# Three sums of weights moved from VectorE to GpSimd, and a new order of the passage from attention to the feed-forward stage

**Profiler page.** How to read it: one execution, slowest core, us unless ns; L and a number is a source line. 1 busy time by engine, 2 the same in 40 slices (tenths; PEclk the granted TensorE clock), 3 DMA queues, 4 the chain that set the end, 5 groups by cost and what they waited for, 6 DMA issues and landing times.

```text
span 506.0 us, 6338 instructions
## 1 busy us (share of the span) xinstructions
PE 467.6 (92%) x2202; PEld 224.9 (44%) x2202; DVE 351.4 (69%) x517; ACT 250.5 (49%) x330; POOL 245.9 (49%) x263
## 2 busy tenths in 40 slices
PE   8969999999999999999529999985999999998997
PEld 5625388444444444444104444431444444443444
DVE  1756898754899879998897676776552677765323
ACT  3566968425466453486130666674440566665000
POOL 0000004267766564777532579959522377777000
PEclk9989999999999999999778999998899999998999
DMA  8993023934677975858267000004187000000111
GB/s 282 421 369 139 0 85 104 289 66 84 114 198 167 223 137 116 182 125 151 42 114 117 3 0 2 0 0 74 46 178 141 21 1 0 1 1 0 43 62 63
DMA packets 89902, 52.64 MB, mean 104 GB/s; under 512 B 81552, under 2 KB 82064, under 8 KB 88464
## 3 DMA queue, kind: packets, MB, share of 16 engines
q1 hardware_dynamic: 89584, 52.10, 40.5%
q10 hardware_dynamic: 288, 0.16, 0.1%
HBM read 28.13 MB, written 4.19 MB: 64 GB/s over the span
## 4 chain that ended last, share of the span: by engine, by line
PE 39%; POOL 19%; DVE 14%; ACT 11%; issue 8%; DMA 5%; SPq 2%; DVEq 0%; ACTq 0%; POOLq 0%
PE psum L1575 16%; PE psum L1521 9%; PE psum L1506 6%; POOL work L735 5%; POOL v_region L725 4%; PE psum L1468 4%; DMA v_region<-in_wo 3%; POOL g_region L725 2%; POOL x_rows L668 2%; DVE g_region L1206 2%; ACT g_region L762 2%; DVE work L1305 2%; ACT work L806 2%; DVE work L1302 2%; ACT g_region L901 2%
## 5 line engine op out<-in xcount | busy, mean ns | idle before, releaser
L1541 PE MATMUL psum<-v_region,g_region 128*128 128x512 f16 x544 | 123.6, 379 | 2.9 <-ACT work L909 1.5
L1521 PE MATMUL psum<-v_region,work 128*128 (+1 forms) x384 | 88.5, 389 | 16.4 <-DMA work<-spare 10.4
L1541 PEld LDWEIGHTS psum<-v_region,g_region 128*128 128x128 f16 x544 | 52.8, 98 | 68.3 <-issue 2.1
L1506 PE MATMUL psum<-g_region,work 128*128 (+1 forms) x360 | 80.0, 379 | 1.1 <-DMA work<-x_parts 1.1
L1521 PEld LDWEIGHTS psum<-v_region,work 128*128 128x128 f16 x384 | 38.2, 100 | 64.8 <-issue 11.6
L1575 PE MATMUL psum<-g_region,v_region 128*128 128x512 f16 (+1 forms) x246 | 56.6, 361 | 0.0
L1506 PEld LDWEIGHTS psum<-g_region,work 128*128 128x128 f16 x360 | 35.1, 98 | 43.9 <-DMA work<-x_parts 1.6
L651 POOL TENSOR_TENSOR spare<-work,spare 128x1024 f16<-128x1024 f32 x16 | 35.0, 2188 | 24.1 <-ACT spare L836 24.1
L1575 PE MATMUL psum<-g_region 128*128 128x512 f16 x128 | 39.5, 416 | 7.5 <-issue 7.5
L735 POOL TENSOR_TENSOR work<-work 128x512 f32<-128x512 f32 x22 | 27.9, 1269 | 27.1 <-ACT work L917 27.1
L1327 DVE TENSOR_TENSOR work<-work,psum 128x512 f32<-128x512 f32 x22 | 15.1, 689 | 35.5 <-POOL work L735 35.5
(11 more groups left out here) (143 smaller groups left out, 797.0 us busy)
## 6 DMA issues: line engine op xcount, KB each, us to landing
work<-in_wffn SPq DMA_DIRECT2D x15, 512.0 KB, 4.3
x_res<-in_wq SPq DMA_DIRECT2D x4, 1024.0 KB, 16.2
out<-spare SPq DMA_DIRECT2D x15, 256.0 KB, 2.0
g_region<-in_wkcq SPq DMA_DIRECT2D x4, 768.0 KB, 15.3
v_region<-in_wo SPq DMA_DIRECT2D x3, 1024.0 KB, 15.2
x_res<-in_x SPq DMA_DIRECT2D x3, 1024.0 KB, 5.3
g_region<-in_wqr SPq DMA_DIRECT2D x4, 384.0 KB, 14.2
g_region<-in_wkckv SPq DMA_DIRECT2D x1, 1024.0 KB, 7.2
```

Source lines behind the costliest of these rows:

```text
L1506: last = nc.tensor.matmul(scores_ps(k)[:, n * 512:(n + 1) * 512], xt[:, m, sx, c, :], g_at(sy, c, b, n), start=c == 0 and sx + sy == 0, st ...
L1521: last = nc.tensor.matmul(out_ps(k), pt[:, m, sx, q, :], v_at(q, sy, b), start=q == 0 and sx + sy == 0, stop=q == PAIRS - 1 and sx == 1)
L1541: last = nc.tensor.matmul(ps, blocks(w, c), operand(o, sx, c), start=begin and c == 0 and (sx, w) == terms[0], stop=end and c == 1 and (sx ...
```

**Starting point.**

| what | before |
|---|---|
| median of 3 runs | 506.05 us (505.75 to 506.85) |
| the profiled execution's own time | 507.97 us |
| its span in the profile | 506.0 us |
| PE busy | 467.6 us (92%) |
| DVE busy | 351.4 us (69%) |
| ACT busy | 250.5 us (49%) |
| POOL busy | 245.9 us (49%) |
| mean granted clock of TensorE | 0.97 of full speed |

**Task.**

```python
def reference(x, ctx_512, g_xattn, g_ffn, Wq, w_kc_q, w_kc_kv, W_qr, W_kr, Wo,
              wq_gate, s_gate, wq_up, s_up, wq_down, s_down):
    # x: 4 x 512 x 512 f32, ctx_512: 4 x 64 x 128 f32, 16 heads
    x = x + tanh(g_xattn[0]) * xattn(layernorm(x), ctx_512, ...)
    x = x + tanh(g_ffn[0]) * ffn(layernorm(x), ...)
    return x

def xattn(hidden_q, kv_c, ...):
    q_hk = (hidden_q @ Wq.T).reshape(b, s, H, K)
    q_big = einsum('bshk,hkq->bshq', q_hk, w_kc_q)
    kv_rope = kv_c * cos[None] + rotate_half(kv_c) * sin[None]
    q_r = einsum('bshq,hqr->bhsr', q_big, W_qr)
    k_r = einsum('bld,hdr->bhlr', kv_rope, W_kr)
    attn = softmax(einsum('bhsr,bhlr->bhsl', q_r, k_r))
    ctx_c = einsum('bhsl,bld->bhsd', attn, kv_rope)
    ctx_lat = einsum('bhsd,hkd->bshk', ctx_c, w_kc_kv)
    return ctx_lat.reshape(b, s, H * K) @ Wo.T

def ffn(x, ...):                      # 512 -> 1408 -> 512, integer weights
    gate = silu(qlinear(x, wq_gate, s_gate))
    up = qlinear(x, wq_up, s_up)
    return qlinear(gate * up, wq_down, s_down)

def qlinear(x, wq, scale):
    return einsum('bsd,hd->bsh', x, (wq - 128.0) * scale[:, None])
```

**Patch.** The sums s1, s2 and the new a21 are formed by GpSimd, in pieces spread over periods 9 to 14, and s4 stays on VectorE; TensorE waits for each sum just ahead of the first product that reads it. VectorE finds the weights' maxima in period 13 and the flag in period 14, where both stood in period 15. SyncE transposes the probabilities ahead of the duo rows and of the two small transfers of the maxima. ScalarE casts the probabilities ahead of the duo rows. The duo rows of tile 4 move from the last chunks of the first duo to behind it, and the stores between duo rows are put in another order. The down products wait for the hidden parts chunk by chunk, and the first product of the second duo waits no longer for all results, the seventh does.

```diff
         X1, X = 0, 1
-        SUM_STEPS = 21
+        S1_STEPS, S2_STEPS, S3_STEPS, S4_STEPS = 6, 5, 3, 7
+        def a11(a):
+            return w_span(0, a)
+        def a12(a):
+            return w_span(0, QUARTER_W + a)
+        def a21(a):
+            return w_span(1, a)
+        def a22(a):
+            return w_span(1, QUARTER_W + a)
+        def s1_of(a):
+            return sum_span(0, a)
+        def s2_of(a):
+            return sum_span(1, a)
+        def s4_of(a):
+            return sum_span(2, a)
+        def segments(dst, one, other):
+            found, a = [], 0
+            while a < QUARTER_W:
+                spans = [at_a(a) for at_a in (dst, one, other)]
+                width = min([QUARTER_W - a] + [room for _, room in spans])
+                found.append([span[:, 0:width] for span, _ in spans])
+                a += width
+            return found
...
             transpose_rows(2)
             for t in range(NT):
-                if t == NT - 1:
+                if t >= 1:
+                    transpose_probabilities(t - 1)
+                if t == NT - 2:
                     sp.wait_ge(tensor_max, 6)
                     sp.dma_start(gathered[0:1, :].rearrange("a (p k) -> a p k", k=4), tens_max[:, 4:8]) \
                         .then_inc(max_gathered, 16)
-                    sp.wait_ge(max_known, 1)
-                    sp.dma_start(all_max[:, 4:8], worst.unsqueeze(1).to_broadcast([1, P, 4])).then_inc(max_spread, 16)
                 if t > NT - TPB:
                     for s in range(2):
                         transpose_duo_rows(t - 1 - (NT - TPB), s)
-                if t >= 1:
-                    transpose_probabilities(t - 1)
+                if t == NT - 1:
+                    sp.wait_ge(max_known, 1)
+                    sp.dma_start(all_max[:, 4:8], worst.unsqueeze(1).to_broadcast([1, P, 4])).then_inc(max_spread, 16)
                 for n in PIECES_OF_PERIOD.get(t, ()):
...
                 sp.dma_start(out_d[:, t, :], o_sb[t % TPB]).then_inc(out_stored[t % TPB], 16)
-            for s in range(2):
-                transpose_duo_rows(TPB, s)
+            def transpose_both(n):
+                for s in range(2):
+                    transpose_duo_rows(n, s)
             store(0)
-            transpose_duo_rows(TPB + 1, 0)
+            transpose_both(TPB)
             store(1)
-            transpose_duo_rows(TPB + 1, 1)
+            transpose_both(TPB + 1)
             store(2)
-            transpose_duo_rows(TPB + 2, 0)
             store(3)
-            transpose_duo_rows(TPB + 2, 1)
+            transpose_both(TPB + 2)
             store(4)
-            transpose_duo_rows(TPB + 3, 0)
+            transpose_both(TPB + 3)
             store(5)
-            transpose_duo_rows(TPB + 3, 1)
             for t in range(6, NT - 1):
...
                         pool.wait_ge(x2_loaded[1], 16 * n)
                     nc.gpsimd.tensor_tensor(lo_rows(a, b), rows, hi_rows(a, b), ALU.subtract).then_inc(x2_lo_ready, 1)
+            weight_sum_steps = [0]
+            def sum_of_weights(parts, op):
+                for out, in0, in1 in parts:
+                    nc.gpsimd.tensor_tensor(out, in0, in1, op).then_inc(weight_sums, 1)
+                    weight_sum_steps[0] += 1
+            def weight_sums_of_period(t):
+                s1_parts, s2_parts = segments(s1_of, a21, a22), segments(s2_of, s1_of, a11)
+                s3_parts = segments(a21, a11, a21)
+                if t == 9:
+                    pool.wait_ge(piece_cast, PPW + 4)
+                    sum_of_weights(s1_parts[0:3], ALU.add)
+                elif t == 10:
+                    pool.wait_ge(piece_cast, 2 * PPW)
+                    sum_of_weights(s1_parts[3:], ALU.add)
+                    pool.wait_ge(weight_sums, S1_STEPS)
+                    sum_of_weights(s2_parts[0:1], ALU.subtract)
+                elif t == 11:
+                    sum_of_weights(s2_parts[1:3], ALU.subtract)
+                elif t == 12:
+                    sum_of_weights(s2_parts[3:], ALU.subtract)
+                elif t == 13:
+                    sum_of_weights(s3_parts[0:1], ALU.subtract)
+                elif t == 14:
+                    sum_of_weights(s3_parts[1:], ALU.subtract)
...
                 elif t >= NT - TPB:
                     second_part_of_duo_rows(t - (NT - TPB))
+                weight_sums_of_period(t)
...
                 pool.wait_ge(ffn_scales_ready, 1)
                 pool.wait_ge(piece_cast, PIECES)
-                pool.wait_ge(sums_step, SUM_STEPS)
+                pool.wait_ge(weight_sums, S1_STEPS + S2_STEPS + S3_STEPS)
+                pool.wait_ge(s4_step, S4_STEPS)
                 nc.gpsimd.memset(zeros, 0.0).then_inc(zeros_ready, 1)
...
                     if p == 0 and 2 <= j < 4 + NEWTONS:
                         normalisation(X1, DUO, DUO, [j - 2])
-                    if p == 0 and j == JCH - 2:
-                        second_part_of_duo_rows(TPB)
                 second_parts_of_hidden(p * JCH + JCH - 1)
             duo(0)
-            for i in range(1, TPB):
+            for i in range(TPB):
                 second_part_of_duo_rows(TPB + i)
...
                 for k in range(2):
                     normalise(xn[k], p * DUO + (1 - k) * TPB + i).then_inc(x2_norm_ready, 1)
+            def first_part_of_duo_rows(n):
                 if n:
...
                 first_part_of_probabilities(i)
                 if i >= NT - TPB:
+                    first_part_of_duo_rows(i - (NT - TPB))
                     first_part_of_duo_sums(i - (NT - TPB))
...
                     act.wait_ge(gate2_ready, n + 1)
                     nc.scalar.activation(gate2_sb, gate2_sb, ACT.Silu, scale=sg[:, j:j + 1]).then_inc(silu_ready[1], 1)
-                    if p == 0 and j == JCH - 3:
-                        duo_rows(TPB)
-                    if p == 0 and j == JCH - 2:
-                        first_part_of_duo_sums(TPB)
                 first_parts_of_hidden(p * JCH + JCH - 1)
             act.wait_ge(p_lo_ready, NT)
             duo(0)
-            for i in range(1, TPB):
+            for i in range(TPB):
                 duo_rows(TPB + i)
+                first_part_of_duo_rows(TPB + i)
                 first_part_of_duo_sums(TPB + i)
...
                 nc.vector.tensor_tensor(row_of("t4"), row_of("b21"), row_of("t2"), ALU.subtract).then_inc(t_ready, 1)
-            summed = [0]
-            def sum_of_weights(dst, one, other, op):
-                a = 0
-                while a < QUARTER_W:
-                    spans = [at_a(a) for at_a in (dst, one, other)]
-                    width = min([QUARTER_W - a] + [room for _, room in spans])
-                    out, in0, in1 = (span[:, 0:width] for span, _ in spans)
-                    nc.vector.tensor_tensor(out, in0, in1, op).then_inc(sums_step, 1)
-                    summed[0] += 1
-                    a += width
-                dve.wait_ge(sums_step, summed[0])
...
             statistics_of_period = {0: (4, 5, 6, 7), 4: (8, 9, 10, 11), 5: (12,), 6: (13,), 7: (14, 15)}
             for i in range(NT):
                 if i == NT - 1:
-                    weight_maxima()
                     residual(i - LAG - 1)
...
                 for n in PIECES_OF_PERIOD.get(i, ()):
                     maximum_of_piece(n)
-                if i == NT - 1:
-                    weight_flag()
+                if i == NT - LAG:
+                    weight_maxima()
                 if i >= NT - TPB:
                     sums_of_duo_rows(i - (NT - TPB))
-                if i == 10:
-                    dve.wait_ge(piece_cast, 2 * PPW)
-                    sum_of_weights(s1_of, a21, a22, ALU.add)
-                elif i == 11:
-                    sum_of_weights(s2_of, s1_of, a11, ALU.subtract)
-                elif i == 14:
-                    sum_of_weights(a21, a11, a21, ALU.subtract)
+                if i == NT - 2:
+                    weight_flag()
             residual(NT - 4)
             residual(NT - 3)
-            sum_of_weights(s4_of, a12, s2_of, ALU.subtract)
+            dve.wait_ge(weight_sums, S1_STEPS + S2_STEPS)
+            for out, in0, in1 in segments(s4_of, a12, s2_of):
+                nc.vector.tensor_tensor(out, in0, in1, ALU.subtract).then_inc(s4_step, 1)
             dve.wait_ge(max_spread, 16)
...
-            assert summed[0] == SUM_STEPS, summed
             for i in range(TPB):
...
                     dve.wait_ge(u3_ready, n + 1)
                     hidden(n)
-                    if p == 0 and j == JCH - 3:
-                        sums_of_duo_rows(TPB)
...
             duo(0)
+            sums_of_duo_rows(TPB)
             for t in range(DUO):
...
                     for j in range(JCH):
                         gate_and_up(p * JCH + j, j)
-                    for d in range(2):
-                        pe.wait_ge(h_lo_ready[d], (p + 1) * JCH - 1)
                     for i in range(DUO):
...
```

(16 more changed lines are left out.)

**Predicted.** The prediction took TensorE to bound the kernel, 467.6 of 506 us busy, leaving its pauses to be had. Passage 8.5, first duo 4 and second duo 2 make 14.5 us, or 491.5 us, with 486 to 499 in 8 of 10 cases.

**After the run.** The kernel now needs 1.5% less time.

| what | before | after |
|---|---|---|
| median | 505.9 us (505.69 to 506.85, 4 runs) | 498.4 us (497.83 to 499.06, 4 runs) |
| span of the profiled execution | 506.0 us | 497.1 us |
| PE busy | 467.6 us | 465.7 us (94%) |
| DVE busy | 351.4 us | 334.9 us (67%) |
| POOL busy | 245.9 us | 262.3 us (53%) |

The ratio is 0.9849, with a 95% interval of 0.9828 to 0.9869. The time is 7.5 us shorter, half of the 14.5 us forecast, and lies in the forecast range of 486 to 499 us, at its upper end. The profiled execution took 499.06 us.

A forecast was written before the change was run, and what follows sets the result against it.

The forecast's parts named there:

- The passage: From the attention's end to the feed-forward stage: both causes of TensorE's pauses go, first feed-forward product near 269.5 us, 8.5 us saved.
- TensorE's two long pauses: In the passage: 6.03 us for a residual behind a VectorE sum and 9.93 us for tile 14's transpose; both causes removed.
- tile 15's softmax is the next wait: In the passage, after both pauses: tile 15's transposed probabilities come at 263 us, against some 271 before.
- GpSimd 2 to 3 us behind with its sums: In the passage: GpSimd's periods 10 to 14 fill up to about 10.4 us, making it 2 to 3 us late for tile 15.
- the 18 forecast: GpSimd's three sums of 2816 columns each, at 2188 ns for 1024 columns: 6.0 us each, 18 us in all.
- at 271 as the prediction read it: In the kernel before: tile 15's transposed probabilities taken to come at some 271 us.
- The down products: In both duos: TensorE's waits shrink, gaining about 4 us up to the second duo and 2.1 us at its end.
- some 6 us sooner: First duo's down products: with waits by chunk and no duo rows on GpSimd in chunk 9, the first tile ends this much earlier.
- It put 2 us on the second duo: End of the second duo: its down products gain their 2.1 us, entered as 2 in the sum.
- the prediction's 9 us: First duo's down products: duo rows 4 to 7 follow each other at 9 us from 351 us on, their VectorE sums holding up results.
- The other side: Passage: GpSimd's sums take twice as long beside VectorE, some 18 us later, kernel about 507.5 us; chance of slower 0.08.
- The 285 us: Start of the feed-forward stage if GpSimd's sums take twice as long beside VectorE, with the kernel at about 507.5 us.

**Why the prediction was right in direction and mis-sized, most of all in the down products.**

**The main cause of the measured outcome, shown.** The kernel fell from 505.9 to 498.4 us chiefly because the passage from attention to the feed-forward stage became 6.5 us shorter, 45.80 to 39.31 us from tile 15's scores to the first feed-forward product; the gate and up products behind it gave another 2.3 us, and the rest all but cancels. With only the sums moved to GpSimd the passage took 43.26 us and the kernel 504.06 us, 0.995 of the kernel before; with only the new order (the sums back on VectorE) it took 42.79 us and 501.79 us, 0.990; with both the ratio is 0.985. Each part alone gave 2.5 or 3.0 of the 6.5 us: the sum on VectorE held up a residual and the scores behind it, and SyncE held up the transpose of tile 14's probabilities behind the weights' flag.

**The passage: mechanism right, size 8.5 us forecast, 6.5 measured.** The prediction said that TensorE's two long pauses, 6.03 us for a residual and 9.93 for a transpose, go and that tile 15's softmax is the next wait, with its probabilities transposed at 263 us and the first feed-forward product near 269.5. Both pauses went, but TensorE still waited 1.27, 3.84 and 3.60 us for residuals on VectorE, which the prediction did not have, and the first feed-forward product came at 270.75. With the residual of tile 12 taken out of the way TensorE did wait for tile 15's transpose, until 262.22 us in a run whose passage began 1.44 us sooner, so 263.7 in the time of the kernel after, and the passage was then only 0.2 us shorter. The cause that the prediction gave for this transpose's lateness, GpSimd 2 to 3 us behind with its sums, was wrong. The three sums took some 18.4 us, as the 18 forecast, but GpSimd was not late for tile 15: it waited 0.40 us for VectorE. (Before, tile 15's transpose was over by 266.6 us, and not at 271 as the prediction read it; its sum does not use that number.) The timeline of the kernel after, VectorE and GpSimd in periods 14 and 15:

```profile
240.83 1.96 POOL L690 TENSOR_TENSOR work<-work,row_inv 128x1024 f32<-128x1024 f32 x1 [0.40 <-DVE row_inv L1202]
240.94 2.12 DVE L1252 TENSOR_TENSOR x_sums<-work 128x256 f32<-128x256 f32 x1
...
243.90 1.06 DVE L1235 TENSOR_REDUCE part_max<-gathered 1x4 f32<-1x512 f32 x1
...
248.11 1.19 DVE L1182 TENSOR_REDUCE row_max<-psum 128x16 f32<-128x1024 f32 x1
...
253.84 1.96 POOL L690 TENSOR_TENSOR work<-work,row_inv 128x1024 f32<-128x1024 f32 x1 [0.40 <-DVE row_inv L1202]
```

Tile 15's scores lay ready from 236.8 us (231.44 + 5.34), and VectorE took them up at 248.11, behind the duo rows' sums and the flag (243.90 to 246.45). With the flag behind tile 15's sums, besides the earlier residual, the passage shortened by only 0.8 us, since GpSimd's sum then stood in the way until 253.40 us. The chains lie within 1 to 2 us of each other, so taking one pause away gives little.

**The gate and up products: not priced.** The prediction had no term for the eleven chunks of the first duo. They took 2.3 us less (68.89 to 66.64). Before, TensorE paused 1.49 us in them, in the eleventh chunk, just after ScalarE and VectorE had worked on the duo rows of tile 4 (row operands of the second duo). With only the sums moved this pause stayed (1.23 us). In the kernel after, where these duo rows come behind the loop, it is gone.

**The down products: the failed step.** The prediction put 4 us on the first duo: its first tile ends "some 6 us sooner", and the sums of duo rows on VectorE, which hold up results, take 2 of them back. It put 2 us on the second duo, whose pause of 2.13 us was to go. Measured are 2.7 us up to the second duo's start, 2.3 of them from the gate and up products, and a loss of 1.0 behind it: 1.7 us in place of 6. The step that failed in the first duo is not the first tile but what it is worth at the duo's end:

| from the first feed-forward product to | before | after | difference |
|---|---|---|---|
| the end of the gate and up products | 68.89 | 66.64 | -2.3 |
| the end of the first tile of down products | 81.67 | 74.84 | -6.8 |
| the end of the second tile | 86.42 | 81.28 | -5.1 |
| the start of the fifth tile | 95.92 | 94.27 | -1.7 |
| the second duo | 115.95 | 113.27 | -2.7 |

The first tile ended 6.8 us sooner. Then 1.7 us went to the clock: behind the pause of 3.44 us the second tile's first eleven products took 4.22 us, where eleven take 2.54 at full clock; before, the low clock fell into the first tile. Another 3.33 us went into a pause ahead of the fifth tile, and 0.9 us came back at the second duo's start, where TensorE had paused 0.88 us before. The timeline of the kernel before, TensorE at the start of the second tile:

```profile
359.60 2.54 PE L1575 MATMUL psum<-g_region 128*128 128x512 f16 x11
```

and of the kernel after, the same place and the engines ahead of the fifth tile, which starts at 365.02:

```profile
345.59 4.22 PE L1593 MATMUL psum<-g_region 128*128 128x512 f16 x11
...
357.37 1.64 POOL L701 TENSOR_TENSOR x_rows<-work,x_rows 128x768 f16<-128x768 f32 x1 [4.99 <-DMA v_region<-x_rows]
...
361.13 1.52 ACT L868 ACTIVATE work<-x_res,ln_bias,ln_scale 128x512 f32<-128x512 f32 x2 [4.21 <-POOL x_rows L701]
362.68 0.43 DVE L1251 TENSOR_TENSOR x_sums<-work 128x256 f32<-128x256 f32 x1 [5.71 <-ACT work L868]
...
364.28 0.68 DVE L1356 TENSOR_TENSOR spare<-psum,down_row 128x512 f32<-128x512 f32 x1
```

The fifth tile needs the third tile's result (L1356). On VectorE this stands behind the sums of a tile of duo rows (362.68), these behind ScalarE's normalised rows, these behind GpSimd's duo rows of the tile before, and these behind a DMA transpose. One round takes 8.6 to 8.7 us (353.96, 362.68, 371.31), so the prediction's 9 us were right, but 2 us were too little for what the rounds cost. In these runs this limit did not depend on how early the first tile ended. In five kernels with the new order (the kernel after, and those with the sums on VectorE, with the down products' waits up front, with tile 12's residual earlier, and with the flag behind tile 15's sums besides) the fifth tile began 94.1 to 94.4 us after the first feed-forward product. So the waits by chunk bring nothing here: with two of them put back up front the first tile ended 0.7 us later and the fifth began at 94.12 us against 94.27, and the kernel took 499.32 us, at a ratio of 0.9843 against 0.9849.

In the second duo the pause of 2.13 us did not go but became one of 3.06 us inside the first tile, which ended only 0.7 us sooner (74.46 us after the duo's start against 75.20). A tile cannot end before the last hidden part is there (the low f16 half of the gated activations, made by GpSimd), and this came 7.3 us after the end of the gate and up products both before (460.52 to 467.85) and after (450.66 to 457.97), while the products of ten chunks cover only 4.3 us. The lag builds up in the chunk loop: GpSimd's additions, VectorE's products, ScalarE's casts and GpSimd's second parts follow each other in a ring. The timeline of the kernel after, GpSimd in the last chunks of the first duo, where the ring is the same:

```profile
333.33 1.27 POOL L799 TENSOR_TENSOR work<-work 128x512 f32<-128x512 f32 x1
...
339.76 1.27 POOL L799 TENSOR_TENSOR work<-work 128x512 f32<-128x512 f32 x1
...
343.94 1.15 POOL L789 TENSOR_TENSOR v_region<-work,g_region 128x512 f16<-128x512 f32 x1 [1.69 <-ACT g_region L966]
```

A chunk is 6.43 us there and 6.05 on TensorE (66.6 / 11), and over ten chunks the difference is 3.8 us. In the first duo the first chunk's hidden part came 9.7 us after the chunk's start on TensorE (270.75 to 280.49), the eleventh's 13.7 us after its own. With GpSimd's additions put ahead of its second parts a chunk grew to 7.53 us and the kernel to 520.78, which shows how this ring holds TensorE once it is longer still. No kernel here has the ring open, so that an open ring would bring the missing time is argued and not shown.

The loss of 1.0 us in the second duo is that of one execution: behind the 3.06 us pause the clock fell and cost 1.7 us. In the kernel with the flag behind tile 15's sums, which has the same code in both duos, it did not fall there; the first duo took 113.38 us and the second 111.37, which is 3.3 us in all against before, still in place of 6.

**The other side.** The prediction's way to a slower kernel was that GpSimd's sums take twice as long beside VectorE. They took 2.12 us for 1024 f16 columns, against the 2.19 us per 1024 columns from which it was worked out; it was VectorE that was blocked. (The 285 us that the prediction gave for this case do not follow from its own numbers: 269.5 and 18 make 287.5.)

**What to carry to other kernels.**

Time won at the start of a stage is worth only what is left of it at the end, so look for the next wait that does not depend on it; here 6.8 us at the first tile were 1.7 at the fifth. Before a pause is priced, look for a ring of engines that ends in it: compare its period with the busiest engine's, and multiply the difference by the number of turns. In these runs, moving a wait without shortening what it waits for moved the pause. Work put on GpSimd can also cost VectorE time where VectorE runs operations with two SBUF inputs, so look at what VectorE does at that moment and not only at GpSimd's free time. When two or three chains end within a few us of each other, price a change by the second chain.

**What the runs showed of the hardware.**

VectorE and GpSimd held each other up. A VectorE addition of 128x256 took 0.42 us in most places and 2.12 us where it began 0.11 us after a GpSimd multiplication of 1.96 us, and it ended 0.27 us after that one. A reduction from PSUM was not touched: it took 1.19 us at 248.11 (L1182) beside a GpSimd subtraction from 247.63 to 249.75. The other way round, where VectorE's product from 299.16 to 300.64 began first, in the kernel with GpSimd's additions put first, a GpSimd subtraction took 1.62 us in place of 1.16. The Trainium skill says for this ("SBUF — State Buffer", section "Who interferes with whom"): a VectorE instruction with two SBUF inputs contends with a GpSimd instruction that reads SBUF, and the later one is blocked for the whole of the other. The trace agrees, with 2.12 us in place of 0.42.

The granted clock after a pause of TensorE differs between runs of nearly the same code. The windows view in the second duo's down products, first of the kernel after, whose pause there was 3.06 us (columns: window, its length, busy us of PE, PEld, DVE, ACT and POOL with counts, granted clock, DMA share, GB/s):

```profile
455.00:458.00 3.00, 0.00 (x0) 0.00 (x0) 1.71 (x3) 1.72 (x3) 1.32 (x3) 1.00 0.00 0
458.00:460.00 2.00, 1.97 (x7) 0.82 (x8) 1.29 (x2) 0.00 (x0) 1.09 (x1) 0.69 0.03 8
460.00:462.00 2.00, 2.00 (x6) 0.65 (x5) 0.09 (x1) 0.00 (x0) 0.00 (x0) 0.50 0.34 131
```

and of the kernel with the early residual, whose pause was 3.02 us:

```profile
456.00:459.00 3.00, 0.04 (x1) 0.00 (x0) 1.74 (x3) 1.75 (x3) 1.31 (x3) 1.00 0.00 0
459.00:461.00 2.00, 1.94 (x9) 0.90 (x10) 1.26 (x2) 0.00 (x0) 1.12 (x2) 1.00 0.03 8
```

In the first the clock fell to 0.50, the lower level (1.2 GHz), and eleven products took 4.22 us; in the second it stayed at full speed (2.4 GHz) and eleven took 2.54. A pause of 2.13 us in the same place of the kernel before was followed by the lower clock too (eleven products in 4.15 us), and one of 2.02 us in the kernel with the flag behind tile 15's sums, ahead of the first duo's fifth tile, was not (88 products in 19.17 us, as after). So a pause of 2 to 3 us can cost 1.7 us more or nothing, and a stage that has such a pause differs by that much between runs, which is more than some of the effects looked for here.
